# Layer 3: a convolution placed ahead of the turning of the input, and GpSimd's subtractions in one early stretch

### Which function is being tuned?

```python
x = x + _L2_ffn_ref(_L2_cond_ref(x, ...), gate_w, w1, w2)    # its expert results are put back in layer 3's first step
x = x + _L3_ffn_ref(_L3_cond_ref(x, itok_B_0_8, W1, b1, W2, b2, gamma, beta), w1, conv_w, conv_b, w2)

def act_quant(x):
    scale = 127.0 / jnp.clip(jnp.max(jnp.abs(x), axis=-1, keepdims=True), 1e-05)
    return jnp.clip(jnp.round(x * scale), -128, 127) / scale

def bit_linear(x, w):            # w is rounded to -1, 0, 1 times a scale
    xq = x + jax.lax.stop_gradient(act_quant(x) - x)
    wq = w + jax.lax.stop_gradient(weight_quant(w) - w)
    return jnp.einsum('bsd,hd->bsh', xq, wq)

# _L3_ffn_ref
h = bit_linear(x, w1)                                   # 256 -> 1024
h = depthwise_conv1d(h.transpose(0, 2, 1), conv_w, conv_b)   # 3 taps along the sequence
h = h.transpose(0, 2, 1)
h = jax.nn.silu(h)
return bit_linear(h, w2)                                # 1024 -> 256
```

### What was edited?

TensorE: in each lap the order second product of the tail, turning of the input, convolution 6, convolution 7 becomes second product, convolution 6, turning of the input, convolution 7. GpSimd: all four subtractions of the next pair's expert results stand ahead of the power of the norm; before, two stood ahead of it and two behind. ScalarE: the copy of the first half of those results moves from behind the copies of the put-back results to behind the first piece of the 8-bit hidden values; the second half's copy stays.

```diff
@@ GpSimd
                 if ahead:
-                    lower_results(f + 1, 0)
-                    lower_results(f + 1, 1)
+                    for piece in range(PIECES):
+                        lower_results(f + 1, piece)
                 if f is not None:
                     pool.wait_ge(ve_ready, f + 1)
                     nc.gpsimd.tensor_tensor(small[:, 1, :], small[:, 0, :], neghalf[:], ALU.pow).then_inc(rs_ready, 1)
-                if ahead:
-                    lower_results(f + 1, 2)
-                    lower_results(f + 1, 3)
@@ ScalarE
-                if ahead:
-                    upper_results(f + 1, 0)
                 if b is not None:
                     upper_hidden(b, 2)
                 if f is not None:
@@
                 if o is not None:
                     eight_bit_hidden(o, 0)
+                if ahead:
+                    upper_results(f + 1, 0)
                 if b is not None:
                     gate(b, 0)
@@ TensorE
                 for c in range(HC):
                     if c == 6:
                         tail(second_product)
+                    if c == 7:
                         front(turn_input)
                     back(convolve, c)
```

### What does the profiler show before the change?

The page is one execution under the profiler, slowest core; times in us unless marked ns, Lnnn a source line. Parts: engine busy times, 40 slices in busy tenths (PEclk is TensorE's granted clock), DMA queues, the critical chain, the costliest instruction groups (busy, mean ns, idle before and its releaser), DMA issues. The chain is left out here.

```text
span 1427.5 us, 19524 instructions
## 1 busy us (share of the span) xinstructions
PE 1222.0 (86%) x6106; PEld 946.4 (66%) x6106; DVE 998.2 (70%) x1974; ACT 628.2 (44%) x1136; POOL 336.9 (24%) x282
## 2 busy tenths in 40 slices
PE   1889999999999999774478899999946899999995
PEld 1567676776767677552247778888945677777774
DVE  6778686969696967252957875555445798888785
ACT  2134344443434344431544355555633445555452
POOL 3130404041313231302244133333222111222000
PEclk9999999999999999876569999999977999999998
DMA  4322122212121202000121211110042222122100
GB/s 142 106 60 69 50 75 59 74 59 74 59 74 59 69 21 75 15 1 29 56 89 34 85 59 60 59 59 30 1 114 64 67 70 76 41 62 78 34 15 30
DMA packets 55591, 84.07 MB, mean 59 GB/s; under 512 B 13004, under 2 KB 45788, under 8 KB 51188
## 3 DMA queue, kind: packets, MB, share of 16 engines
q1 hardware_dynamic: 48608, 75.12, 17.2%
q10 hardware_dynamic: 6932, 8.30, 1.7%
HBM read 74.75 MB, written 8.65 MB: 58 GB/s over the span
## 5 line engine op out<-in xcount | busy, mean ns | idle before, releaser
L1444 DVE TENSOR_TENSOR hid_lo<-hid,hid_hi 128x512 fp32r<-128x512 f32 x128 | 93.4, 734 | 100.9 <-ACT hid_hi L1346 100.5
L1919 PE MATMUL bank<-hc_part,taps 128*128 128x512 f32 x576 | 150.5, 409 | 0.0
L1345 ACT ACTIVATE hid<-bank 128x512 f32<-128x512 f32 x128 | 76.5, 597 | 141.8 <-PE bank L1268 141.8
L1285 PE MATMUL bank<-w2hi,hid_hi 128*128 128x256 f32 x512 | 131.1, 288 | 4.3 <-ACT hid_hi L1346 4.3
L1285 PE MATMUL bank<-w2lo,hid_hi 128*128 128x256 f32 x512 | 129.7, 285 | 0.0
L1919 PEld LDWEIGHTS bank<-hc_part,taps 128*128 128x128 f32 x576 | 108.6, 193 | 26.7 <-ACT hc_part L1637 1.9
L413 ACT ACTIVATE hid<-bank 128x512 f32<-128x512 f32 x64 | 38.2, 596 | 189.3 <-PE bank L747 186.2
L747 PE MATMUL bank<-hg_part,wproj 128*128 128x512 f32 x384 | 113.9, 432 | 8.5 <-DVE hg_part L586 5.3
L1285 PEld LDWEIGHTS bank<-w2hi,hid_hi 128*128 128x128 f32 x512 | 98.8, 193 | 15.4 <-ACT hid_hi L1346 7.6
L747 PE MATMUL bank<-du_part,wfc 128*128 128x512 f32 x384 | 104.7, 413 | 1.2 <-DVE mean_r L603 1.2
L747 PE MATMUL bank<-xa_part,w 128*128 128x512 f32 x384 | 100.7, 401 | 4.5 <-DVE xa_part L723 4.2
(11 more groups left out here) (251 smaller groups left out, 2701.7 us busy)
## 6 DMA issues: line engine op xcount, KB each, us to landing
w1raw<-in_L_ffn_w SPq DMA_DIRECT2D x8, 1024.0 KB, 5.5
w2raw<-in_L_ffn_w SPq DMA_DIRECT2D x8, 1024.0 KB, 4.8
w1e<-in_L_ffn_w SPq DMA_DIRECT2D x8, 1024.0 KB, 4.8
w2e<-in_L_ffn_w SPq DMA_DIRECT2D x8, 1024.0 KB, 4.8
places_b<-places SPq DMA_DIRECT2D x32, 256.0 KB, 4.5
xc<-in_xp SPq DMA_DIRECT2D x32, 129.0 KB, 2.2
xu<-in_xp SPq DMA_DIRECT2D x32, 128.0 KB, 2.3
xd<-in_xp SPq DMA_DIRECT2D x32, 128.0 KB, 2.3
```

Source lines behind the costliest of these rows:

```text
L1285: nc.tensor.matmul(sums_of(place, i), hid_hi[:, g % 2, i * P:(i + 1) * P], wpart[:, c, :], start=c == 0 and i % 2 == 0 and wpart is w2hi, ...
L1345: nc.scalar.activation(hid[:, g % 2, :], bank[g % 2][:], ACT.Gelu_apprx_tanh)
L1444: nc.vector.tensor_tensor(hid_lo[:, g % 2, :], hid[:, g % 2, :], hid_hi[:, g % 2, :].bitcast(F32), ALU.subtract).then_inc(lo_ready, 1)
L1919: return nc.tensor.matmul(out, lhsT, rhs, start=start, stop=stop)
```

### What were the times without the change?

| what | value |
| --- | --- |
| median of 3 runs | 1432.25 us (1428.79 to 1438.39) |
| the profiled execution, its own time | 1429.34 us |
| its span in the trace | 1427.5 us |
| mean granted clock of TensorE | 0.932 |
| TensorE busy | 1222.0 us, 86% |
| VectorE busy | 998.2 us, 70% |
| ScalarE busy | 628.2 us, 44% |
| GpSimd busy | 336.9 us, 24% |
| layer 3 in the trace | about 1043 us to the end |
| in 1200 to 1240 us of it: TensorE, VectorE, ScalarE, GpSimd busy | 37.56, 34.61, 22.32, 7.26 us of 40 |

### Faster or slower?

New time over old: 0.9939, so faster.

The changed kernel takes 1424.14 us, median of 11 runs (1419.97 to 1430.87), against 1432.56 us of the kernel before in the same comparison (1424.63 to 1438.39). The ratio is 0.9939, 95% interval 0.9918 to 0.9960: 0.6% faster.

The account below looks back on a forecast made before the run. TensorE, busiest in layer 3, was to be bound in middle laps by the 8.75 us chain from turn to maxima; 2.5 + 5.8 + 1.8 - 1.8 = 8.3 us gained gave 1424 us, range 1416 to 1431.

Parts of the forecast that it names:

- GpSimd's early subtractions would shorten VectorE's chain by 2.1 us a lap: Layer 3, VectorE's normalization: subtractions moved early meet scalings that read PSUM, so the chain shortens by 2.1 us.
- The convolution would fill most of TensorE's wait before the turn, and the wait would move to the turning of the maxima: Middle laps, TensorE: convolution 6, about 2.15 us, fills the 2.44 us wait; the 8.75 us chain then sets the lap.
- The strongest rival: Layer 3: early subtractions stretch VectorE as much, ScalarE's copy delays pieces by 1 us; cost 7 us, 1439 us; slower 0.04.
- Middle laps would gain 0.5 us each, 2.5 us for five: Five middle laps: turn 0.3 us earlier plus chain 0.2 us shorter gives 0.5 us each, 2.5 us together.
- The second lap would gain 5.8 us: Second lap, 5.60 us wait: VectorE 2.1, convolution 2.2 and TensorE's clock falling less about 1.5 us, together 5.8 us.
- The first lap would gain 1.8 us: First lap of layer 3: gains 1.8 us on VectorE.
- The lap without subtractions would lose 1.8 us, and nothing behind it: Last lap with a turn, without GpSimd's work: loses 2.15 - 0.34, or 1.8 us; no later loss counted.
- the sum of 8.3 us: Layer 3's total gain: 2.5 middle laps + 5.8 second lap + 1.8 first lap - 1.8 lap without GpSimd's work.
- the terms for the clock: Second lap, TensorE: granted clock falls less after a shorter wait, about 1.5 us gained; no clock term for other laps.

### Why the total was right, though several of its terms were not

The main cause of the 8.4 us: GpSimd's subtractions no longer stretch VectorE's four centerings of the norm's input, 3.75 us before and 1.67 us after in a middle lap. With GpSimd's and ScalarE's part alone the kernel went from 1433.41 to 1416.72 us. The other part, convolution 6 ahead of TensorE's turning of the input (the turn), takes 7.4 us of this away again. The turn now starts 31.79 us behind the turning of the maxima instead of 30.18, so 1.6 us later than it could. The chain from the turn through VectorE to the next turning of the maxima, and not the wait before the turn, then sets the lap.

- **GpSimd's early subtractions would shorten VectorE's chain by 2.1 us a lap.** Right: 3.75 - 1.67 = 2.08 us. In a middle lap the subtractions stretch nothing in their new place; the scalings beside them, with one operand in PSUM, take the same 0.68 us each. The Trainium skill, "SBUF — State Buffer", section "SBUF: two separate sides", says that GpSimd and a VectorE instruction with two SBUF inputs, or in a mode that uses both ports, take a shared pair of ports as an exclusive lock, and that the later one blocks. The traces agree: one centering took up to 1527 ns beside a subtraction and 472 to 481 ns without one, and a subtraction takes 1270 to 1307 ns undisturbed and up to 1743 ns before.
- **The convolution would fill most of TensorE's wait before the turn, and the wait would move to the turning of the maxima.** Right: 2.44 us before the turn became 0, and 1.75 us stand at the maxima. With the convolution moved alone the same happened (0.35 and 1.75 us), and the kernel took 1431.96 us, a ratio of 0.9994 (0.9973 to 1.0014).
- **The strongest rival: the early subtractions stretch VectorE as much, and ScalarE's later copy delays the pieces behind it, to 1439 us.** Neither was seen: with all subtractions early and ScalarE's copy left where it was the kernel took 1416.84 us, with the copy moved as well 1416.72 us.
- **Middle laps would gain 0.5 us each, 2.5 us for five.** Too small by half: the five gained 5.01 us. Four of them gained 0.65 to 0.72 us, since the step from the maxima to the next turn shrank from 32.26 to 31.79 us and the chain behind the turn was 8.68 us, not 8.75. The fifth gained 2.23 us. In the trace before, the two convolutions behind that lap's turn had taken 6.00 us for 18 matmuls instead of 4.46, after a wait of 2.44 us. The granted clock was 0.77 between 1330 and 1335 us, a mean over its two levels (stretches of these traces show 0.50 and 1.00). In the changed kernel no middle lap is longer than 40.53 us. The forecast counted the clock in the second lap only. Whether other executions of the kernel before have such a lap is not shown, as only one was traced.
- **The second lap would gain 5.8 us.** It gained 4.8 us: from the first lap's turn to the second lap's maxima 50.38 us became 45.56 us. The convolutions behind the turn did keep the full clock, with a wait of 1.75 us instead of 5.60. But 0.7 us were lost earlier in that lap, where the matmuls that follow a wait of over 10 us ran longer at the lower clock: putting back the results took 4.46 us for 32 matmuls, with the granted clock at 0.88, and 4.00 us before, at 1.00. That looks like chance between executions rather than the change: with the convolution moved alone, where the work up to there is that of the kernel before, it took 5.15 us, and in three kernels with GpSimd's subtractions early 3.99, 3.99 and 4.21 us. Another 0.33 us stand as a new wait at the maxima of that lap.
- **The first lap would gain 1.8 us.** Right: 18.79 us from its first turning to its last became 16.99. Here it was not the centering but the four instructions behind it that lost their stretch, 3.49 to 1.67 us; the comparisons of places took 2.43 us instead of 1.42, ahead of a wait.
- **The lap without subtractions would lose 1.8 us, and nothing behind it.** It lost 1.60 us, but the next two stretches lost 0.69 and 0.88 us more, 3.2 us in all. The step that failed is "nothing behind it". TensorE's wait at the maxima grew from 1.58 to 3.66 us: no results are put back ahead of it there, which takes 2.08 us for 16 matmuls in the other laps. The granted clock between 1365 and 1370 us was 0.66: the nine matmuls of the next convolution took 3.27 us instead of 2.37. With the convolution moved alone the wait was again 3.66 us, and the lap behind it lost 1.8 us. In the three kernels where that wait was 1.58 us or less, that lap took 30.92 to 30.94 us, as before. The last stretch, from there to the end, varies by 0.9 us among all the kernels here, so that its part in the change is open.

So it is in part luck that the sum of 8.3 us met 8.46 us in the trace, with errors that cancel: 2.5 us too little in the middle laps against 1.0 us too much in the second and 1.4 us too little loss at the end. The waits and chains of the middle laps came as forecast; the terms for the clock were mis-sized, in both directions, and the 1.5 us of the fifth middle lap may be chance of the one trace.

The loss between the halves: alone they changed layer 3's part of the span by -15.0 us and -0.3 us, together by -8.5 us, 6.8 us less than their sum. These are differences of single traces, whose first laps differ by chance too. The middle laps show the loss most plainly: 39.12 us on average with GpSimd's part alone, 40.50 us with both, 1.38 us a lap. With GpSimd's part alone the turn has its input 0.37 us after TensorE is free, so a convolution of about 2.2 us ahead of it delays the chain that follows. VectorE then idles 2.02 us for the turned input, where it idles 0.49 us with GpSimd's part alone. Letting VectorE form its second maximum in that idle time took the changed kernel to 1414.73 us and a middle lap to 38.70 us, with no wait left before the turn or at the maxima.

### What carries over to other kernels?

A wait of the busiest engine can be filled and still be worth nothing: ask what the work behind the wait feeds, since other work put into the wait can start that chain later, as here by up to 1.6 us. Two changes that each cure the same wait should be tried one at a time; here one alone gave 16.7 us and both together 8.4 us. Look also at an instruction's time with and without a neighbour engine at work: the same four instructions at 3.75 and 1.66 us in two laps of one trace pointed to the main gain.

### What did the runs show of the hardware?

GpSimd's subtractions also stretched VectorE's comparison of places with a number per partition, which has a single SBUF tensor as input: 746 ns without them, up to 1769 ns beside them. It was stretched or not in the runs as the subtractions overlapped it or not, 2.43 or 1.41 us for two.

The granted clock did not fall after every wait of the same length: five middle laps of the kernel before each had a wait of 2.44 us, and only the fifth shows convolutions at 6.00 instead of 4.46 us. After waits of 1.75 us in the middle laps none was slower. After 3.66 us both kernels with such a wait were: nine matmuls took 3.27 and 4.19 us instead of 2.37. And behind one wait of 2.86 us near the end, the same in all six traces, the same four matmuls took 0.63 us in three of them, 0.81 us in one and 1.09 us in two.
